# Causal attention's scores from two float16 parts in three products, in place of one float32 product

### What is the reference?

```python
Q = jnp.einsum('btd,ed->bte', x, Wq)
K = jnp.einsum('btd,ed->bte', x, Wk)
V = jnp.einsum('btd,ed->bte', x, Wv)
Qr = _rotate(Q, cos, sin)
Kr = _rotate(K, cos, sin)
scores = jnp.einsum('bqd,bkd->bqk', Qr, Kr) / jnp.sqrt(jnp.float32(d))
mask = jnp.tril(jnp.ones((T, T), dtype=bool), k=1)
scores = jnp.where(mask[None, :, :], scores, -jnp.inf)
attn = jax.nn.softmax(scores, axis=-1)
out = jnp.einsum('bqk,bkd->bqd', attn, V)
```

### What does the change do?

The rotated queries and keys are multiplied by a power of two that comes from the norm of the weights, and are kept as a float16 high part and a float16 low part (the rest). A block of scores is the sum of three float16 products for each chunk: high by high, high by low, low by high. VectorE folds the scale into the rotation's multiplications; ScalarE copies the high part; GpSimd subtracts it for the low part, VectorE for the first two pieces. The scale's inverse goes into the exponential and its bias. The rotation first lands in a float32 buffer (two for the first four pieces, then one). The plan of tasks is shifted to make room for the new ones: "ws", "wt", "wu" make the scale, "ql" the parts.

```diff
@@ -264,21 +266,21 @@
 
     def write(self):
         add = self.add
-        add(-2, "ln0 ln1 ctx0 ctx1 nm0 nm1 kv0 turn0 turn1 kv1 qk1 zp0 zp1 kv2 qk0 kv3 v0 v1 ln2 ctx2 ctx3 ln3 ln4")
-        add(-1, "nm2 kv4 kv5 turn2 turn3 zk0 zk1")
-        add(0, "qk3 qk2 kv6 kv7 zk2 zk3")
-        add(1, "v2 v3 ctx4 ctx5 kv8 zt0")
+        add(-2, "ln0 ln1 ctx0 ctx1 nm0 nm1 ws0 kv0 turn0 turn1 wt0 kv1 wu0 qk1 kv2 qk0 ql1 kv3 v0 v1 ln2 ql0 ctx2 ctx3 kv4 ln3 ln4")
+        add(-1, "nm2 kv5 turn2 turn3 zp0 zp1")
+        add(0, "qk3 qk2 kv6 kv7 zk0 zk1")
+        add(1, "ql3 v2 v3 ctx4 ctx5 kv8 ql2 zk2 zk3 zt0")
         add(2, "wp0 nm3 kv9 kv10 ctx6 ctx7 kv11")
         add(3, "kv12 kp0 turn4 turn5 wq0 zv0 zv1")
         add(4, "qk5 pk0")
-        add(5, "qk4 qn0 un0")
-        add(6, "v4 v5 kh0 kh1 kh2 kh3 qm0")
-        add(7, "kf0 kf1 kh4 kh5 qt0 qt1")
-        add(8, "kf2 kf3 kh6 kh7 q0 q1 nm4")
-        add(9, "kf4 kf5 kh8 kh9 qs0 turn6 turn7")
-        add(10, "kf6 kf7 kh10 kh11 qk7")
-        add(11, "kf8 kf9 kh12 qk6")
-        add(12, "kf10 kf11 v6 v7 qz0")
+        add(5, "ql5 qk4")
+        add(6, "v4 qn0 un0 v5 ql4 kh0 kh1")
+        add(7, "kh2 kh3 qm0 kf0 kf1")
+        add(8, "kh4 kh5 kf2 kf3 qt0 qt1 nm4")
+        add(9, "kh6 kh7 kf4 kf5 q0 q1 turn6 turn7")
+        add(10, "kh8 kh9 kf6 kf7 qs0 qk7")
+        add(11, "kh10 kh11 kf8 kf9 ql7 qk6")
+        add(12, "kh12 kf10 kf11 v6 v7 ql6 qz0")
         add(13, "kf12 feats0 qs1")
         add(14, "zv2 zv3")
         add(15, "qn1")
...
@@ -329,9 +331,14 @@
             return nc.alloc_sbuf_tensor_at(name, shape, dt, offset=other + skip)
 
         start = area.at
-        qT = [area.place(f"qT{i}", [P, CH, BANK]) for i in range(2)]
-        kT = area.place("kT", [P, CH, T])
+        q_parts = [[area.place(f"qT_{part}{i}", [P, CH, BANK], FP16) for part in ("high", "low")] for i in range(2)]
+        k_parts = [area.place(f"kT_{part}", [P, CH, T], FP16) for part in ("high", "low")]
+        wa_square = over(area.at, "wa_square", [P, 2, CH, D])
         v_sb = area.place("v_sb", [P, TILES, D])
+        wa_norm = area.place("wa_norm", [P, 2])
+        part_unit = area.place("part_unit", [P, 2])
+        part_back = area.place("part_back", [P, 2])
+        exp_scale = area.place("exp_scale", [P, 1])
         probs = [area.place(f"probs2_{i}", [P, T]) for i in range(2)]
         probsT = area.place("probsT", [P, 4, BANK])
         normed_at = area.at
@@ -339,6 +346,7 @@
         normedT = area.place("normedT1", [P, CH, BANK])
         wq_square = over(area.at, "wq_square", [P, CH, D])
         k_diag = over(area.at, "k_diag", [P, P], skip=CH * D * 4)
+        turned = [over(area.at, f"turned{i}", [P, CH, BANK], skip=(1 - i) * PER * D * 4) for i in range(2)]
         normed2 = area.place("normed2", [P, PER, D])
         normedT2 = area.place("normedT2", [P, CH, BANK])
         wa_sb = area.place("wa_sb", [P, CH, 3, D])
...
+                    elif kind == "wt":
+                        act.wait_ge(norms_full, 1)
+                        nc.scalar.activation(wa_norm[:], aux("wt", 0)[:, 0:2], ACT.Sqrt, scale=2.0 * D).then_inc(norms_read, 1)
+                    elif kind == "ql":
+                        act.wait_ge(qk_rotated, 2 * (RANK[n] + 1))
+                        if n % 2 == 0 and n >= 4:
+                            act.wait_ge(s_full, PER * (n // 2 - 1))
+                        nc.scalar.activation(parts_of(n)[0], turned_at(n)[:], ACT.Copy).then_inc(qk_high, 1)
...
@@ -539,7 +567,7 @@
                 if i >= 2:
                     act.wait_ge(tp_full, THROUGH[i - 2])
                 nc.scalar.activation(probs[i % 2][:, 0:width(i)], s_ps[:, 0:width(i)], ACT.Exp, bias=bias[:, i:i + 1],
-                                     scale=SCALE, accum_out=total[:, i:i + 1]).then_inc(probs_ready, 1)
+                                     scale=exp_scale[:, 0:1], accum_out=total[:, i:i + 1]).then_inc(probs_ready, 1)
 
             def copy_group(g):
                 act.wait_ge(tp_full, g + 1)
...
+                    elif kind == "ql" and RANK[n] >= 2:
+                        high, low = parts_of(n)
+                        pool.wait_ge(qk_high, RANK[n] + 1)
+                        for c in range(CH):
+                            nc.gpsimd.tensor_tensor(low[:, c, :], turned_at(n)[:, c, :], high[:, c, :], ALU.subtract).then_inc(qk_low, 1)
...
@@ -661,16 +693,18 @@
 
             def rotations(n):
                 tb, j = divmod(n, 2)
-                dst = kT[:, :, tb * BANK:(tb + 1) * BANK] if j else qT[tb % 2][:]
+                dst, by = turned_at(n), part_unit[:, j:j + 1]
                 if RANK[n]:
                     dve.wait_ge(qk_rotated, 2 * RANK[n])
-                if j == 0 and tb >= 2:
-                    dve.wait_ge(s_full, PER * (tb - 1))
+                if RANK[n] >= 2:
+                    dve.wait_ge(qk_low, CH * (RANK[n] - 1 if RANK[n] <= 4 else RANK[n]))
+                if RANK[n] >= 6:
+                    dve.wait_ge(q_full, 2)
                 dve.wait_ge(table_loaded[tb], 32)
                 dve.wait_ge(qk_full, RANK[n] + 1)
                 even, odd, cos_t, sin_t = aux("qk", n, 0), aux("qk", n, 1), cos_sb[tb % 2], sin_sb[tb % 2]
                 for o, i, tab in ((dst[:, 0, :], even, cos_t), (odd_sin[:], odd, sin_t), (dst[:, 1, :], even, sin_t), (odd_cos[:], odd, cos_t)):
-                    nc.vector.tensor_tensor(o, i, tab[:], ALU.mult).then_inc(qk_read, 1)
+                    nc.vector.scalar_tensor_tensor(o, i, by, tab[:], ALU.mult, ALU.mult).then_inc(qk_read, 1)
 
...
+            def weight_sums():
+                dve.wait_ge(wa_loaded, 16)
+                v_steps.then(nc.vector.tensor_tensor(wa_square[:].rearrange("p j c d -> p c j d"), wa_sb[:, :, 0:2, :], wa_sb[:, :, 0:2, :], ALU.mult))
+                nc.vector.tensor_reduce(wa_norm[:], wa_square[:].rearrange("p j c d -> p j (c d)"), AX.X, ALU.add).then_inc(sums_ready, 1)
+
+            def part_units():
+
+                dve.wait_ge(norms_read, 1)
+                v_steps.then(nc.vector.tensor_scalar(wa_norm[:], wa_norm[:], PART_LEAST, None, ALU.max))
+                v_steps.then(nc.vector.reciprocal(part_unit[:], wa_norm[:]))
+                v_steps.then(nc.vector.tensor_scalar(part_unit[:], part_unit[:], PART_TOP, None, ALU.mult))
+                floor_power(part_unit[:])
+                v_steps.then(nc.vector.reciprocal(part_back[:], part_unit[:]))
+                nc.vector.tensor_scalar(exp_scale[:], part_back[:, 0:1], part_back[:, 1:2], float(D) ** -0.5, ALU.mult, ALU.mult).then_inc(units_ready, 1)
+
+            def low_parts(n):
+                high, low = parts_of(n)
+                dve.wait_ge(qk_high, RANK[n] + 1)
+                for c in range(CH):
+                    nc.vector.tensor_tensor(low[:, c, :], turned_at(n)[:, c, :], high[:, c, :], ALU.subtract).then_inc(qk_low, 1)
+
...
@@ -783,7 +845,9 @@
             def row_max(i):
                 dve.wait_ge(s_full, i + 1)
                 v_steps.then(nc.vector.tensor_reduce(neg_row[:, i:i + 1], s_ps[:, 0:width(i)], AX.X, ALU.max, negate=True))
-                nc.vector.tensor_scalar(bias[:, i:i + 1], neg_row[:, i:i + 1], SCALE, None, ALU.mult).then_inc(bias_ready, 1)
+                if i == 0:
+                    dve.wait_ge(units_ready, 1)
+                nc.vector.tensor_scalar(bias[:, i:i + 1], neg_row[:, i:i + 1], exp_scale[:, 0:1], None, ALU.mult).then_inc(bias_ready, 1)
 
             def residual(i):
                 dve.wait_ge(probs_ready, i + 1)
...
+                    elif kind == "wt":
+                        pe.wait_ge(sums_ready, 1)
+                        nc.tensor.matmul(bank("wt", 0)[:, 0:2], ones_f[:], wa_norm[:], start=True, stop=True).then_inc(norms_full, 1)
...
@@ -937,15 +1004,18 @@
                     pe.wait_ge(*freed(PLAN.given[i]))
                 wide = width(i)
                 tb, kb = i // PER, (wide - 1) // BANK
-                pe.wait_ge(qk_rotated, 2 * (max(RANK[2 * tb], RANK[2 * kb + 1]) + 1))
-                q = qT[tb % 2][:, :, i % PER * P:(i % PER + 1) * P]
+                pe.wait_ge(qk_low, CH * (max(RANK[2 * tb], RANK[2 * kb + 1]) + 1))
+                q_high, q_low = [part[:, :, i % PER * P:(i % PER + 1) * P] for part in q_parts[tb % 2]]
+                k_high, k_low = k_parts
                 for b in range((wide + BANK - 1) // BANK):
                     cols = slice(b * BANK, min((b + 1) * BANK, wide))
                     lo, hi = max(cols.start, i * P), cols.stop
-                    nc.tensor.matmul(s_ps[:, cols], q[:, 0, :], kT[:, 0, cols], start=True, stop=False)
-                    if hi > lo:
-                        nc.tensor.matmul(s_ps[:, lo:hi], ident_b[:], causal[:, lo - i * P:hi - i * P], start=False, stop=False)
-                    last = nc.tensor.matmul(s_ps[:, cols], q[:, 1, :], kT[:, 1, cols], start=False, stop=True)
+                    for c in range(CH):
```

(33 more changed lines are left out.)

### Where does the old version spend its time?

How to read it: one execution, slowest core, us unless ns; L and a number is a source line. 1 busy time by engine, 2 the same in 40 slices (tenths; PEclk the granted TensorE clock), 3 DMA queues, 4 the chain that set the end, 5 groups by cost and what they waited for, 6 DMA issues and landing times. The chain is left out here.

```text
span 928.9 us, 17988 instructions
## 1 busy us (share of the span) xinstructions
PE 838.8 (90%) x7086; PEld 373.3 (40%) x7086; DVE 727.9 (78%) x1386; ACT 639.8 (69%) x1153; POOL 194.3 (21%) x264
## 2 busy tenths in 40 slices
PE   8989889999798799999999999999999998957666
PEld 5556656555455323222232222222232222325444
DVE  4746754645344789999999999999999997559976
ACT  1223534213222789999999999999999999855783
POOL 2321333000000001033123313331001001611661
PEclk9999999999998889999999999999999998988997
DMA  9000000000000200000000000000000000000002
GB/s 292 24 23 0 2 1 1 1 1 1 0 1 1 91 2 1 2 2 2 2 1 3 2 1 2 2 2 1 2 2 2 2 2 1 2 0 1 1 13 79
DMA packets 8993, 13.29 MB, mean 14 GB/s; under 512 B 1037, under 2 KB 7118, under 8 KB 8654
## 3 DMA queue, kind: packets, MB, share of 16 engines
q1 hardware_dynamic: 8910, 12.15, 3.9%
HBM read 9.92 MB, written 2.10 MB: 13 GB/s over the span
## 5 line engine op out<-in xcount | busy, mean ns | idle before, releaser
L1384 ACT ACTIVATE xprobs<-xs_ps 128x512 f32<-128x512 f32 x819 | 435.9, 597 | 28.1 <-PE xs_ps L1515 14.4
L1412 DVE TENSOR_REDUCE part_max<-m_ps 128x1 f32<-128x512 f32 x704 | 426.6, 678 | 13.6 <-PE m_ps L1491 11.7
L1526 PE MATMUL xo_ps<-xprobs,values_sb 128*32 128x256 f32 (+1 forms) x3328 | 268.8, 394 | 12.2 <-ACT outT L1360 6.9
L1515 PE MATMUL xs_ps<-q_feats,key_feats 52*128 52x512 f16 x819 | 246.4, 386 | 5.6 <-ACT xprobs L1384 4.1
L1491 PE MATMUL m_ps<-key_feats,q_feats 50*128 50x512 f16 x704 | 216.0, 384 | 0.0
L1526 PEld LDWEIGHTS xo_ps<-xprobs,values_sb 128*32 128x32 f32 (+1 forms) x3328 | 67.5, 108 | 150.3 <-ACT xprobs L1384 124.4
L1515 PEld LDWEIGHTS xs_ps<-q_feats,key_feats 52*128 52x128 f16 x819 | 54.2, 94 | 178.1 <-ACT xprobs L1384 142.8
L549 ACT ACTIVATE probsT<-tp 128x512 f32<-128x512 f32 (+3 forms) x43 | 23.4, 544 | 134.0 <-PE tp L956 134.0
L970 PE MATMUL o_ps<-v_sb,probsT 128*128 128x256 f32 x302 | 78.5, 386 | 3.5 <-DVE x_sb L792 3.4
L970 PEld LDWEIGHTS o_ps<-v_sb,probsT 128*128 128x128 f32 x302 | 52.9, 190 | 15.2 <-issue 7.0
L1191 POOL TENSOR_TENSOR normal<-out_sb,xtotal_inv 128x256 f32<-128x256 f32 x16 | 9.9, 619 | 213.3 <-DVE xtotal_inv L1201 213.3
(11 more groups left out here) (259 smaller groups left out, 1058.4 us busy)
## 6 DMA issues: line engine op xcount, KB each, us to landing
out_dram<-x_sb SPq DMA_DIRECT2D x8, 256.0 KB, 2.1
x_sb<-x_dram SPq DMA_DIRECT2D x3, 512.0 KB, 9.8
cos_sb<-cos_dram SPq DMA_DIRECT2D x4, 256.0 KB, 5.3
sin_sb<-sin_dram SPq DMA_DIRECT2D x4, 256.0 KB, 5.4
ctx_sb<-ctx_in_dram SPq DMA_DIRECT2D x1, 1024.0 KB
q_feats<-max_rows SPq DMA_DIRECT2D x64, 2.0 KB
w1f<-w_dram SPq DMA_DIRECT2D x1, 1024.0 KB, 5.6
w2f<-w_dram SPq DMA_DIRECT2D x1, 1024.0 KB, 7.6
```

The lines of the kernel that those rows point to most:

```text
L1384: nc.scalar.activation(probs[n % 2][0:keys, h, :], score_bank(r, k, h)[0:keys, :], ACT.Exp, scale=1.0 / GAIN).then_inc(exps_done, 1)
L1412: nc.vector.tensor_reduce(parts[:, t, h, c:c + 1], bank[:], AX.X, ALU.max).then_inc(max_read, 1)
L1515: nc.tensor.matmul(score_bank(r, k, h)[0:keys, :], key_feats[half, (r % GROUPS * HG + h) // 2, k * P:k * P + keys], q_feats[r % GROUPS][ha ...
L1526: last = nc.tensor.matmul(o_ps[h * 32:(h + 1) * 32, cols], values_sb[0:keys, k, g * HG + h, :], probs[n % 2][0:keys, h, cols], start=k == ...
```

### How long did it take before?

| what | before |
|---|---|
| time, median of 3 runs (lowest to highest) | 932.23 us (930.95 to 932.41) |
| the profiled execution: its time, its span | 930.88 us, 928.9 us |
| mean granted TensorE clock | 0.974 |
| TensorE matmul busy, whole span | 838.8 us (90%) |
| VectorE, ScalarE, GpSimd busy | 727.9, 639.8, 194.3 us |
| self-attention | from 0 to about 292 us |

### What was predicted before the run?

TensorE was taken to bound the first 292 us, where the change acts. 13 us saved on scores, less 4.5 us for exposed start, weight sums and later waits, gave 8.5 us net: 923.5 us, range 917.5 to 929.

### Did it help?

| | before | after |
|---|---|---|
| median (lowest to highest) | 932.18 us (930.95 to 932.41, 4 runs) | 940.86 us (937.56 to 943.89, 4 runs) |
| span of the profiled execution | 928.9 us | 937.6 us |
| mean granted TensorE clock | 0.974 | 0.967 |
| TensorE matmul busy | 838.8 us | 830.3 us |
| VectorE, ScalarE, GpSimd busy | 727.9, 639.8, 194.3 us | 740.3, 649.2, 210.3 us |

What follows compares the result with a forecast made beforehand.

Steps and rivals of the forecast that it cites:

- TensorE bounds this stage, and VectorE's row maximum waits for the scores: First 292 us: TensorE is the bound, VectorE's row maximum waits behind the scores, GpSimd and ScalarE mostly stand idle.
- Three float16 products save 0.4 us for a block of 512 columns, 13 us in all: Scores: a block takes 1.3 us instead of 1.7; 28 blocks save 11.2 us, narrower ones 2.0 us more.
- Nearly all of it reaches the end of the stage: End of the first 292 us: nearly all of the 13 us off TensorE arrives; later stages stay unchanged.
- At the start the copy and the two subtractions are exposed by 2.5 us, and the sums of the weights' squares cost 1 us: Before the first scores: a copy and two VectorE subtractions add 2.5 us; sums before the first rotation may hold TensorE 1 us.
- The low parts on GpSimd lie in idle time, later waits cost 1 us: After the start: twelve GpSimd subtractions of about 1.3 us fit idle time; later waits for parts cost 1 us.
- The way to a slower kernel: float16 products at the 0.38 us of their records: Scores: at 0.38 us, not 0.22, a block takes 2.3 us and the kernel some 953 us; chance of slower 0.04.

### Why was the prediction wrong?

It forecast 923.5 us, 8.5 us faster; measured were 940.86 us, 8.7 us slower. The direction was wrong. The main cause of the outcome is the order of tasks at the opening, which the change rearranged: one block of cross-attention keys, the fifth, was moved ahead of the moments (mean and variance) of the later rows of x. With that block put back alone, and all float16 work kept, the kernel took 934.07 us; with the clearing of the probabilities on GpSimd put back too, 932.57 us. The kernel before, with float32 products and only these two moves, took 940.65 to 945.03 us against its 932.2. The order explains the 8.3 us that lie between the changed kernel and the old time. That the forecast gain of 8.5 us did not come even in the old order has other causes, in the steps below. Times of row maxima are their starts in a trace; the 16 row tiles are counted from 0.

- *TensorE bounds this stage, and VectorE's row maximum waits for the scores.* Right. The stage ends later because TensorE stood still and ran at half clock.
- *Three float16 products save 0.4 us for a block of 512 columns, 13 us in all.* Right in mechanism, a little too small. A block went from 1.7 to 1.29 us, and the scores of the 16 tiles from 62.9 to 47.1 us, 15.8 us less. Blocks of 129 columns got cheaper as well (0.55 us before in tile 12, 0.40 after), which the sum had put at nothing.
- *Nearly all of it reaches the end of the stage.* Not so. The changed kernel made up 8.5 us from tile 9 to tile 15, where little but the scores differs; ahead of that more than the saving was spent on waits and on the lower clock. From the first row maximum to the last, the kernel before took 238.4 us, the changed kernel with the opening's order put back 233.2 us, and with the low parts on VectorE besides 229.7 us: 5.2 and 8.7 us less.
- *At the start the copy and the two subtractions are exposed by 2.5 us, and the sums of the weights' squares cost 1 us.* This is the step that failed. The sums held TensorE for 1.02 us, as forecast, but the first row maximum came 12.6 us late. The estimate added up new operations and took the order of the old ones as fixed. In the new order TensorE waited 4.77 us for context copies that stood on ScalarE behind the queries' high part, and 3.99 us for normalised rows that stood on VectorE behind the key block's reading; each wait went with a stretch at half clock. Putting the old order back made the first row maximum 5.2 us earlier (38.67 against 43.88 us). The other 7.4 us are twice the 3.5 us forecast. In the old order the rotation of the first queries ended 3.4 us later than in the kernel before (30.93 against 27.52 us), in part (0.8 us) because GpSimd's two additions took 1.65 and 1.72 us, instead of 1.27 each, while VectorE subtracted for the keys' low part. The scores followed 4.0 us behind it instead of 0.6: 1.6 us went by before the high copy started, as the root of the variance stood ahead of it on ScalarE.
- *The low parts on GpSimd lie in idle time, later waits cost 1 us.* Wrong in the middle of the stage. GpSimd was idle, but while it subtracted, two VectorE copies of 32 columns took 2.30 us instead of 0.26, and TensorE waited 3.34 us. From the second row maximum to the last, TensorE's waits of over 0.3 us sum to 26.1 us, against 19.3 before: 6.8 us more, not 1. With all low parts on VectorE, row maximum 8 to 9 took 23.0 us instead of 27.5, and the whole kernel 938.09 us against 940.86, intervals overlapping; on top of the old opening the same edit made the last row maximum 3.8 us earlier, and took the kernel from 932.57 to 930.25 us.
- *The way to a slower kernel: float16 products at the 0.38 us of their records.* Did not happen; they start 0.21 to 0.22 us apart. The kernel became slower in a way that was not on the list.
- *The clock.* Not in the sum at all. Before, it was granted in full until 275 us. Afterwards TensorE ran for some 24 us at the lower level of its two (1.2 instead of 2.4 GHz), which is 12 us of full clock, in the opening, at 80, at 118 and at 152 us, each time beside a wait of 1.7 to 4.8 us.

The ledger up to the last row maximum closes roughly. The scores without waits and at full clock took some 16 us less (62.9 less the 0.9 us of a wait, against 45.7 us in the kernel with the old order). The lower clock cost 9.8 us while TensorE was busy, and TensorE's waits of over 0.3 us grew from 20.9 to 37.4 us, 16.5 us (the first wait, of 2.8 us in every kernel, is left out). That is 10 us net, against the 10.6 us seen. With the old order and the low parts on VectorE the waits came to 28.0 us and the lower clock to 6.8 us, 5.5 us of it while TensorE was busy, and the kernel only drew level at 930.25 us. This kernel takes 42.8 us between the row maxima 7 and 9, against 40.3 before; the shifted plan moved 3.5 us of query projections into that stretch.

The Trainium skill, page "SBUF — State Buffer", section "Who interferes with whom", says that VectorE's copies and scalar operations in the modes that use both of its ports, and its operations with two SBUF inputs beside a GpSimd instruction that reads SBUF, share a port pair with GpSimd, and that the later one blocks for the whole instruction. The traces agree in the durations: the copies at 151.81 us ended when GpSimd's subtraction did (2.30 against 2.27 us), and the scalar operation on 4 columns at 31.75 us took 1.57 us and ended with GpSimd's clearing (33.32 us). The second of the two clearings is recorded as starting 0.08 us behind the scalar operation, so which came first there is not settled by the trace.

### What carries over to other kernels?

A change that inserts operations into a hand-written order also moves the old ones. Cost it by walking each engine's new queue: for every task, what now stands ahead of it, and whether the engine that bounds the stage stands still at it. The one moved block, which needs no extra time itself, cost 6.8 us here.

Work on an idle GpSimd is not free if VectorE copies stand beside it (2.30 us instead of 0.26 for two small ones here); and a saving on TensorE can be spent twice, by a wait and by the lower clock behind it.

### What did the runs show of the hardware?

- In a TensorE wait of 4.77 us the granted clock fell to 0.50, and what followed took twice its time: four records of a key block took 3.78 us, against 1.98 us at full clock in the kernel before (at 29.70 us). The Trainium skill, page "TensorE: Matmul & The Clock Gate", section "HAM oscillation — how this bites in real kernels", describes such returns to half clock behind waits of TensorE; the trace agrees.
- The same wait does not always bring the clock down. A wait of 1.7 us ahead of a 65-column transpose stands in all the kernels between 65 and 82 us. The clock fell behind it in the changed kernel (0.65 from 80 to 84 us), with the low parts on VectorE in either order of the opening, and with the clearing early; it stayed at 1.00 in the kernel before, with the opening's order back, and with the fifth key block back. In the same way a wait of 2.33 us for the key tokens was followed by a lower clock in the changed kernel (0.50 from 120 to 122 us) and by 1.00 with the fifth key block back (the wait ahead of 110.13 us). What decides this was not isolated.
- The hold works in both directions. A VectorE scaling of 3328 columns (1.95 us, at 112.72 us) ran beside GpSimd's subtraction of the queries' low part, and the latter took 3.80 us instead of the 2.27 us it took at 151.81 us.
- Shortening TensorE's first wait by 1.4 us, with the clearing on GpSimd early, made every row maximum of the table 1.1 us earlier, the last one too; in the time of the kernel it does not show (940.76 against 940.86 us, four executions each). Removing the second wait, of 3.99 us, with the fifth key block back, took 6.8 us off the kernel.
